# Longer DRAM rows, modulation columns of the first batch row on VectorE, and new instruction orders in an AdaLN retention block

## What was changed

The host lays out x, out, the projection weights and wmod so that each partition reads or writes rows of 2 KB and more. The columns sa and 1 + ca of batch row 0 are computed on VectorE from a transposed part of wmod (a new input, 512 KB) and silu(c[0]); the matmuls for all other columns come later, in one group, into another PSUM bank, from one load of the whole wmod (1.5 MB instead of 0.25 + 0.25 + 1 MB). Unit 0's modulated h is made in two halves, each signalled by itself, and its qk product is taken half by half. The warm-up matmuls go from 18 to 26 and the fill from 12 to 16. All orders are new.

```diff
-WARM = 18
+WARM = 26
...
     "PE": steps(
-        "0:cols 0:ht 0:fill.12 0:qk 0:vg 0:rows 0:qkt 0:cols.1 0:vg.1 0:sc 0:st 1:ht 0:o 0:o.1 1:qk 1:vg 0:yt "
-        "0:st.1 1:vg.1 0:had 0:proj 2:ht 1:qkt 1:st 0:had.1 0:had.2 0:had.3 2:qk 0:h2t 2:vg 1:sc 0:up 2:st 2:qkt "
...
+        "0:ht 0:fill.16 0:vg 0:qk 0:vg.1 1:ht 0:rows 0:qkt 0:cols 0:sc 0:st 1:qk 0:o 0:o.1 1:vg 0:had 0:st.1 "
+        "1:vg.1 0:yt 0:had.1 2:ht 1:qkt 0:proj 0:had.2 2:vg 2:qk 2:vg.1 0:h2t 0:had.3 3:ht 1:st 1:sc 0:up 2:qkt "
...
     "DVE": steps(
-        "0:stats 0:norm 0:cols 0:wqk 1:stats 0:hlo 1:norm 0:rope 0:qb 0:w13 0:cols.1 0:sc 0:sc.1 0:rows 0:st "
-        "2:stats 0:ss 1:hlo 0:ss.1 0:wo 0:y 0:y.1 1:rope 0:ytlo 0:st.1 2:norm 0:w13.1 0:w2 0:proj 2:hlo 0:w2.1 "
...
+        "0:stats 0:mul 0:norm 0:sum 1:stats 0:hlo 0:wqk 1:norm 0:rope 0:qb 1:hlo 2:stats 3:stats 0:sc 0:sc.1 0:st "
+        "1:rope 0:ss 0:cols 0:rows 0:ss.1 2:norm 0:y 0:y.1 0:wo 0:st.1 0:w2 0:ytlo 4:stats 2:hlo 0:proj 2:vlo "
...
     "ACT": steps(
-        "0:wqk 0:h 0:wvg 0:vg 0:rows 0:w13 0:qb 0:qkt 0:wo 0:vg.1 0:kspl 1:h 0:ss 0:ss.1 1:vg 0:yt 1:vg.1 0:w2 "
...
+        "0:wqk 0:wvg 0:h 0:vg 0:vg.1 0:silu 1:h 0:wo 0:qb 0:rows 0:qkt 0:kspl 0:w13 0:w13.1 0:ss 0:ss.1 1:vg 0:w2 "
...
-            sp.dma_start(c_sb[:], c_t).then_inc(in_c.sem, 16)
+            sp.dma_start(c_row[:], c_0.to_broadcast([P, D])).then_inc(in_crow.sem, 16)
             load_x(0)
-            for i in range(2):
-                sp.dma_start(wmod_sb[:, :, i * D:(i + 1) * D], wmod[:, :, i * D:(i + 1) * D]).then_inc(in_mod1[i].sem, 16)
+            sp.dma_start(wmod_t[:], wmod_cols).then_inc(in_wt.sem, 16)
+            sp.dma_start(raw_qk[:], w_qk).then_inc(in_wqk.sem, 16)
             sp.dma_start(ident[:], ident_in).then_inc(in_id.sem, 16)
-            sp.dma_start(raw_qkvg[:, :, 0:QK], w_qkvg[:, :, 0:QK]).then_inc(in_wqk.sem, 16)
-            sp.dma_start(raw_qkvg[:, :, QK:QK + VG], w_qkvg[:, :, QK:QK + VG]).then_inc(in_wvg.sem, 16)
+            sp.dma_start(raw_vg[:], w_vg).then_inc(in_wvg.sem, 16)
             sp.dma_start(trig_sb[:, 0], trig[:, 0]).then_inc(in_trig[0].sem, 16)
             load_x(1)
             sp.dma_start(raw_w2[:], w2).then_inc(in_w2.sem, 16)
+            sp.dma_start(c_sb[:], c_t).then_inc(in_c.sem, 16)
             sp.dma_start(cst[:], consts).then_inc(in_cst.sem, 16)
             sp.dma_start(trig_sb[:, 1], trig[:, 1]).then_inc(in_trig[1].sem, 16)
-            sp.dma_start(wmod_sb[:, :, 2 * D:6 * D], wmod[:, :, 2 * D:6 * D]).then_inc(in_mod2.sem, 16)
+            sp.dma_start(wmod_sb[:], wmod).then_inc(in_mod.sem, 16)
...
+                elif kind == "mul":
+                    dve.wait_ge(a_crow.sem, 1)
+                    dve.wait_ge(in_wt.sem, 16)
+                    dve.tensor_tensor(prod[:], wmod_t[:], c_row[:].unsqueeze(1).to_broadcast([P, 2 * KC, D]), ALU.mult
+                                      ).then_inc(d_prod.sem, 1)
+                elif kind == "sum":
+                    dve.wait_ge(d_prod.sem, 1)
+                    first = mod_cols[:, 0, 0:2].rearrange("p n h -> p (n h)")
+                    dve.reduce_sum(first, prod[:], AX.X).then_inc(d_sum.sem, 1)
+                    dve.wait_ge(d_sum.sem, 1)
+                    dve.tensor_scalar(mod_cols[:, 0, 1], mod_cols[:, 0, 1], 1.0, None, ALU.add).then_inc(d_cols0.sem, 1)
...
+                elif kind == "hlo" and u == 0:
+                    for kc in range(KC):
+                        dve.wait_ge(a_h0.sem, kc + 1)
+                        split(d_h0lo, h1_lo[:, kc], h32a[:, kc], h1_hi[:, kc])
...
+                elif kind == "h" and u == 0:
+                    act.wait_ge(t_ht.sem, 1)
+                    act.wait_ge(d_cols0.sem, 1)
+                    for kc in range(KC):
+                        act.activation(h32a[:, kc], pa[:, kc * UT:(kc + 1) * UT], ACT.Identity, bias=mod_cols[:, 0, 0, kc:kc + 1],
+                                       scale=mod_cols[:, 0, 1, kc:kc + 1]).then_inc(a_h0x.sem, 1)
+                        act.wait_ge(a_h0x.sem, kc + 1)
+                        act.activation(h1_hi[:, kc], h32a[:, kc], ACT.Copy).then_inc(a_h0.sem, 1)
```

More of the change, by code:

```diff
@@ L55 @@
     "SP": steps(
-        "0:rows 0:rows.1 0:rows.2 0:rows.3 1:qb 2:qb 3:qb 4:qb 5:qb 6:qb 0:out 7:qb 1:out 2:out 3:out 4:out 5:out "
+        "0:rows 0:rows.1 0:rows.2 0:rows.3 1:qb 2:qb 3:qb 0:out 4:qb 5:qb 1:out 6:qb 7:qb 2:out 3:out 4:out 5:out "
         "6:out 7:out"),
     "PE": steps(
[11 rows of a table removed]
-    "DVE": steps(
[14 rows of a table removed]
[11 rows of a table added]
+    "DVE": steps(
[14 rows of a table added]
         "7:up.3 7:hid.3 7:out"),
     "ACT": steps(
[11 rows of a table removed]
-    "POOL": steps(
[7 rows of a table removed]
[12 rows of a table added]
+    "POOL": steps(
[7 rows of a table added]
 }
@@ L117, in after, with adaln_block_kernel @@
         return (u - self.first) * self.per + k + 1
-def adaln_block_kernel(nc, x, c_t, w_qkvg, w_o, gnorm, w13, w2, wmod, ident_in, consts, trig, gate_dram, out):
+def adaln_block_kernel(nc, x, c_t, c_0, w_qk, w_vg, w_o, gnorm, w13, w2, wmod, wmod_cols, ident_in, consts, trig, gate_dram, out):
     with ExitStack() as ctx:
@@ L147, in adaln_block_kernel @@
         ss, vo, rso = (sb(n, [P, UNITS, 2, HEADS]) for n in ("ss", "vo", "rso"))
-        wqkvg_hi = sb("wqkvg_hi", [P, KC, QK + VG], F32R)
+        wqk_hi, wvg_hi = sb("wqk_hi", [P, KC, QK], F32R), sb("wvg_hi", [P, KC, VG], F32R)
         with ExitStack() as scope:
-            raw_qkvg = sb("raw_qkvg", [P, KC, QK + VG], scope=scope)
-        wqkvg_lo = sb("wqkvg_lo", [P, KC, QK + VG], F32R)
+            raw_qk, raw_vg = sb("raw_qk", [P, KC, QK], scope=scope), sb("raw_vg", [P, KC, VG], scope=scope)
+        wqk_lo, wvg_lo = sb("wqk_lo", [P, KC, QK], F32R), sb("wvg_lo", [P, KC, VG], F32R)
         wo_hi = sb("wo_hi", [P, KC, D], F32R)
@@ L180, in adaln_block_kernel @@
         qb = sb("qb", [P, 2, 2, 2, P], F32R)
+        with ExitStack() as scope:
+            wmod_t, prod = sb("wmod_t", [P, 2 * KC, D], scope=scope), sb("prod", [P, 2 * KC, D], scope=scope)
+            c_row = sb("c_row", [P, D], scope=scope)
         p32 = sb("p32", [P, 2, HEADS, P])
@@ L193, in adaln_block_kernel @@
         with ExitStack() as scope:
-            wmod_sb = sb("wmod_sb", [P, KC, 6 * D], scope=scope)
+            wmod_sb = sb("wmod_sb", [P, 6, KC, D], scope=scope)
         y_hi, y_lo = sb("y_hi", [P, KC, UT], F32R), sb("y_lo", [P, KC, UT], F32R)
@@ L209, in adaln_block_kernel @@
         in_x0 = [sem(f"in_x{u}") for u in range(2)]
-        in_xr, in_c, in_id, in_cst, in_mod2, in_wqk, in_wvg, in_wo, in_w2, in_gn = (
-            sem("in_" + n) for n in "xr c id cst mod2 wqk wvg wo w2 gn".split())
-        in_mod1 = [sem(f"in_mod1_{i}") for i in range(2)]
+        in_xr, in_c, in_crow, in_id, in_cst, in_wt, in_mod, in_wqk, in_wvg, in_wo, in_w2, in_gn = (
+            sem("in_" + n) for n in "xr c crow id cst wt mod wqk wvg wo w2 gn".split())
+        a_crow, d_prod, d_sum, d_cols0 = (sem(n) for n in "a_crow d_prod d_sum d_cols0".split())
         in_trig = [sem(f"in_trig{i}") for i in range(2)]
@@ L222, in adaln_block_kernel @@
         t_cols, t_rows, t_had = (sem(n) for n in "t_cols t_rows t_had".split())
-        d_st1, d_mv1, p_ve1, p_rs1, d_xn1, t_ht, a_h32, a_h1, d_h1lo = (
-            sem(n) for n in "d_st1 d_mv1 p_ve1 p_rs1 d_xn1 t_ht a_h32 a_h1 d_h1lo".split())
+        d_st1, d_mv1, p_ve1, p_rs1, d_xn1, t_ht = (
+            sem(n) for n in "d_st1 d_mv1 p_ve1 p_rs1 d_xn1 t_ht".split())
+        a_h32, a_h1, d_h1lo = (sem(n, 1, 1) for n in "a_h32 a_h1 d_h1lo".split())
+        a_h0x, a_h0, d_h0lo = (sem(n) for n in "a_h0x a_h0 d_h0lo".split())
         t_qk, d_rope, p_rope, t_qkt, a_qkt, a_k = (sem(n) for n in "t_qk d_rope p_rope t_qkt a_qkt a_k".split())
@@ L289, in load_x @@
             def load_x(u):
-                sp.dma_start(xres[:, u], x[u // 2, u % 2 * UT:(u % 2 + 1) * UT].rearrange("(t p) d -> p t d", p=P)
-                             ).then_inc(in_x0[u].sem, 16)
-            sp.dma_start(c_sb[:], c_t).then_inc(in_c.sem, 16)
+                sp.dma_start(xres[:, u], x[:, u]).then_inc(in_x0[u].sem, 16)
+            sp.dma_start(c_row[:], c_0.to_broadcast([P, D])).then_inc(in_crow.sem, 16)
             load_x(0)
-            for i in range(2):
-                sp.dma_start(wmod_sb[:, :, i * D:(i + 1) * D], wmod[:, :, i * D:(i + 1) * D]).then_inc(in_mod1[i].sem, 16)
+            sp.dma_start(wmod_t[:], wmod_cols).then_inc(in_wt.sem, 16)
+            sp.dma_start(raw_qk[:], w_qk).then_inc(in_wqk.sem, 16)
             sp.dma_start(ident[:], ident_in).then_inc(in_id.sem, 16)
-            sp.dma_start(raw_qkvg[:, :, 0:QK], w_qkvg[:, :, 0:QK]).then_inc(in_wqk.sem, 16)
-            sp.dma_start(raw_qkvg[:, :, QK:QK + VG], w_qkvg[:, :, QK:QK + VG]).then_inc(in_wvg.sem, 16)
+            sp.dma_start(raw_vg[:], w_vg).then_inc(in_wvg.sem, 16)
```

(111 more changed lines are left out.)

## The program it belongs to

```python
mod = (silu(c) @ wmod).reshape(4, 6, 1, 256)
sa, ca, ga, sb, cb, gb = (mod[:, i] for i in range(6))
ga, gb = sign(ga) * max(|ga|, 0.25), sign(gb) * max(|gb|, 0.25)
h = layernorm(x) * (1 + ca) + sa                 # x is 4 x 512 x 256
x = x + ga * retention(h, Wq, Wk, Wv, Wg, Wo, gnorm)   # 4 heads, rotary q and k, state over the tokens, gated
h = layernorm(x) * (1 + cb) + sb
x = x + gb * (fwht(silu(h @ W1.T) * (h @ W3.T)) @ W2.T)   # hidden 1024
```

## The kernel as it stood

| | |
|---|---|
| time, median of 3 runs | 272.59 us (271.57 to 273.45) |
| the profiled execution's own time | 272.81 us |
| its span in the profile | 270.7 us |
| mean granted TensorE clock | 0.974 |
| TensorE busy (matmul) | 254.2 us, 94% |
| VectorE busy | 170.4 us, 63% |
| ScalarE busy | 114.5 us, 42% |
| GpSimd busy | 137.1 us, 51% |
| DMA packets | 11614, of them under 512 B 1476, under 2 KB 9924 (cumulative) |

### Profiler output for the unedited kernel

One profiled execution on the slowest core, in us unless ns is written; L12 is line 12 of the kernel. 1 busy time (PEld: TensorE's weight loads), 2 busy tenths in 40 slices (PEclk: granted clock), 3 DMA queues, 4 the chain that ended last, 5 costly groups with the idle time before them and its releaser, 6 DMA issues.

```text
span 270.7 us, 5044 instructions
## 1 busy us (share of the span) xinstructions
PE 254.2 (94%) x1928; PEld 238.4 (88%) x1928; DVE 170.4 (63%) x342; ACT 114.5 (42%) x233; POOL 137.1 (51%) x158
## 2 busy tenths in 40 slices
PE   6689499799999899999999999999999999999995
PEld 6667486599989898999999899999999999998994
DVE  3366569897867766659574775555676647673322
ACT  2406226644446344546165506435335255224230
POOL 2079685444323733958145826632288536633432
PEclk9779869999999999999999999999999999999999
DMA  5999130000010001001000100003000410000102
GB/s 169 340 392 367 26 137 1 22 1 1 2 39 2 0 2 40 2 0 39 4 0 2 29 12 0 0 4 78 2 0 4 136 58 2 0 2 0 41 0 77
DMA packets 11614, 13.77 MB, mean 51 GB/s; under 512 B 1476, under 2 KB 9924, under 8 KB 11336
## 3 DMA queue, kind: packets, MB, share of 16 engines
q1 hardware_dynamic: 11592, 13.47, 15.4%
HBM read 9.65 MB, written 2.11 MB: 43 GB/s over the span
## 4 chain that ended last, share of the span: by engine, by line
PE 64%; DVE 11%; POOL 10%; DMA 6%; issue 3%; ACT 3%; SPq 2%; ACTq 0%; DVEq 0%
PE pu L369 24%; PE pacc L369 12%; PE pa L369 7%; PE pheads L369 6%; PE pb L369 3%; POOL rso L922 3%; PE pheads L376 3%; DMA xres<-x 2%; DMA gate_dram<-xn 2%; DVE yo L718 2%; POOL yo L968 2%; PE pheads L481 2%; PE pheads L520 2%; DVE xn L610 1%; POOL hid_lo L976 1%
## 5 line engine op out<-in xcount | busy, mean ns | idle before, releaser
L369 PE MATMUL pu<-h_hi,w_hi 128*128 128x256 f32 x256 | 73.4, 287 | 0.6 <-DVE h_lo L591 0.5
L369 PE MATMUL pu<-h_lo,w_hi 128*128 128x256 f32 x256 | 72.4, 283 | 0.0
L369 PE MATMUL pu<-h_hi,w_lo 128*128 128x256 f32 x256 | 72.4, 283 | 0.0
L976 POOL TENSOR_TENSOR hid_lo<-hid,hid_hi 128x512 fp32r<-128x512 f32 x31 | 41.5, 1344 | 41.0 <-ACT hid_hi L909 40.9
L369 PEld LDWEIGHTS pu<-h_hi,w_hi 128*128 128x128 f32 x256 | 49.0, 191 | 1.5 <-DVE h_lo L591 0.9
L369 PEld LDWEIGHTS pu<-h_lo,w_hi 128*128 128x128 f32 x256 | 49.0, 191 | 0.0
L369 PEld LDWEIGHTS pu<-h_hi,w_lo 128*128 128x128 f32 x256 | 49.0, 191 | 0.0
L904 ACT ACTIVATE silu<-pu 128x512 f32<-128x512 f32 x32 | 19.0, 594 | 45.3 <-PE pu L369 45.3
L757 DVE TENSOR_TENSOR hid<-silu,pu 128x512 f32<-128x512 f32 x32 | 21.8, 681 | 24.9 <-PE pu L369 15.5
L369 PE MATMUL pacc<-w_hi,hid_hi 128*128 128x256 f32 x120 | 35.4, 295 | 0.1
L369 PE MATMUL pacc<-w_hi,hid_lo 128*128 128x256 f32 x120 | 33.9, 283 | 0.0
(11 more groups left out here) (147 smaller groups left out, 604.5 us busy)
## 6 DMA issues: line engine op xcount, KB each, us to landing
raw<-w SPq DMA_DIRECT2D x4, 512.0 KB, 10.3
out<-xres SPq DMA_DIRECT2D x7, 256.0 KB, 2.4
xres<-x SPq DMA_DIRECT2D x1, 1536.0 KB, 14.5
qb<-qkt SPq DMA_DIRECT2D x24, 64.0 KB, 2.0
raw_w<-w SPq DMA_DIRECT2D x1, 1024.0 KB, 8.8
wmod_sb<-wmod SPq DMA_DIRECT2D x1, 1024.0 KB, 10.6
gates<-gate_dram SPq DMA_DIRECT2D x1, 1024.0 KB
xres<-x SPq DMA_DIRECT2D x2, 256.0 KB, 4.7
```

The costliest lines, as they stand in the source:

```text
L369: mm = pe.matmul(ps, a, c, start=start and n == 0, stop=stop and n == len(ops) - 1, skip_group_check=True)
L976: pool.tensor_tensor(hid_lo[:, k % 2], hid32[:, k % 2], hid_hi[:, k % 2].bitcast(F32), ALU.subtract).then_inc(p_hid.sem, 1)
```

## Measured

Change in run time: -2.7%.

The changed kernel takes 264.84 us (264.14 to 265.71, 4 runs) against 272.08 us (271.45 to 273.45, 4 runs). The ratio is 0.9729, 95% interval 0.9673 to 0.9784: 7.2 us faster, forecast 6.8.

The account below looks back on a forecast made before the run. TensorE was taken to bound the kernel from about 54 us on, so only the head could move: 272.6 - 3.3 (stall) - 2.0 (clock) - 1.5 (start) = 265.8 us, range 261.0 to 270.8.

Parts of the forecast that it names:

- The stall and the clock: First 54 us: TensorE's whole 3.3 us wait for the first retention state goes; 2.0 of 3.3 us clock loss (20-54 us) returns.
- The start: First 20 us: fewer, longer packets, no wait for modulation matmuls, h in halves; first useful matmul 1.5-2 us earlier, 1.5 us net.
- The later orders: From about 54 us on, where TensorE hardly idles: arithmetic only reordered, so later orders count for zero.
- The strongest way to the other side: Modulation load lands after 20 us, TensorE stalls before gate matmuls, low clock through unit 1, added waits: 274 us; no own chance.

## Afterwards

### Why the prediction was right in its time, and where it failed

The time moved from 272.1 to 264.8 us, and the main cause is the new instruction orders: put alone into the kernel before, with its old DRAM layout and its modulation columns on TensorE, they gave 265.66 us, 6.3 us of the gain. The forecast was 265.8 us, from three terms, all of them in the first 54 us: 3.3 us for a stall of TensorE, 2.0 us of clock, 1.5 us at the start. That the total fits is luck: in the two traces TensorE ended unit 0's third feed-forward piece, at 64.7 us instead of 67.5, only 2.8 us earlier, where 6.8 was forecast, and gained 4.2 us behind it, where nothing was.

- **The stall and the clock (5.3 us forecast).** The mechanism is right for the kernel before. VectorE's list had the gate rows, which wait for a DRAM round trip, ahead of the first retention state, and TensorE waited 3.3 us for that state. With only this one step moved back, the kernel before took 269.05 us instead of 271.97. So the stall, the clock behind it (0.53 from 31 to 38 us before, 1.00 in that run's profile) and what followed were worth 2.9 us together: of what the stall gave, 1.7 us went into a wait for unit 0's retention output and 0.7 us into one for unit 2's norm. The term was sized as if the next steps were ready. That the low clock goes with the stall is also seen in a run with the old start, whose clock was at its upper level ahead of the stall and at 0.57 from 31 to 38 us behind it. In the full change the stall is gone too, but the 2.0 us of clock did not come: the clock fell to 0.51 from 27 to 34 us, and its loss from 20 to 54 us, 3.3 us before, was 3.4 us. TensorE had been busy without a gap from 21.4 us to that fall; from 24.3 to 28.7 us it ran the 32 modulation matmuls of 4 columns each, which the profile counts as busy.

- **The start (1.5 us forecast).** This step failed. The first useful projection started at 15.99 us, 2.0 us later than before, and not 1.5 to 2 us earlier. Longer rows did not help: with x, output and weights back in their old layout the kernel took 264.43 us, the time of the full change. The first statistics of x began at 6.42 us instead of 3.89. The new broadcast row of c is now issued ahead of x; that this is the reason was not tested. The columns on VectorE then stood in the way of GpSimd, and GpSimd in theirs: the inverse root that took 0.70 to 0.72 us before took 1.73 us beside VectorE's product, and the add of 1.0 to two columns, which ended the chain in front of h, took 1.81 us beside GpSimd's split of the value and gate weights. What the layout, the columns, the halves and the longer warm-up bring together is 0.8 us between medians (265.66 to 264.84 us), with ranges that touch, and in the traces ScalarE's first feed-forward step began at 56.27 us without them and at 56.37 us with them. Not even its sign is shown.

- **The later orders (zero forecast).** This was the second failed step. The prediction took the part from 54 us on as bound by TensorE's work and not to be bettered by order. With the old orders put back from 118 us on, behind an undisturbed join, the kernel took 267.95 us against 264.84. In the traces that run needed 147.8 us from ScalarE's step of unit 2's second feed-forward piece to the end, and the full change 145.5: 2.3 us of the gain lie behind 118 us, and about 1.9 us of the 4.2 between 65 and 118 us. The idle time in the profile names only part of it (before, four waits of 1.5 us in all for the scaled retention outputs, one of 0.6 us for a norm). One of them can be followed in the chain. Before, at the last but one unit's second norm, VectorE takes the hidden product first and the norm then takes 2.61 us:

```profile
241.52 0.67 DVE hid L757
242.24 2.61 DVE xn L746 x2
244.89 0.66 PE pheads L376 x4
```

  while GpSimd splits two hidden blocks, one behind the other:

```profile
242.10 2.58 POOL L976 TENSOR_TENSOR hid_lo<-hid,hid_hi 128x512 fp32r<-128x512 f32 x2
```

  After, the norm comes ahead of the product, and GpSimd's one split starts when it is under way:

```profile
237.04 0.74 DVE L771 TENSOR_SCALAR xn<-xres,mv,rs 128x256 f32<-128x256 f32 x2 [1.17 <-POOL rs L959]
237.76 0.69 DVE L782 TENSOR_TENSOR hid<-silu,pu 128x512 f32<-128x512 f32 x1
```

- **The joins.** Half of a schedule did not bring half of the gain, because the old and the new lists do not fit where they meet. The old start with the new later orders took 272.57 us, no gain at all, with a 3.1 us wait and the clock at 0.57 from 71 to 75 us at the join; yet from the same ScalarE step to the end it needed the same 145.5 us as the full change. The new start with the old orders from 62 us on took 271.11 us, with 1.3 us of wait at the join.

The strongest way to the other side, that the larger modulation load lands after 20 us and TensorE stalls in front of the gate matmuls, did not happen: these matmuls began at 22.02 us, right behind the transposes. The low clock that it spoke of did come, but not behind a stall.

What stays open: why the start takes longer in some executions than in others. With the same orders up to 62 us, ScalarE's first feed-forward step began at 54.63 us in the trace of the run with the old orders behind it, and at 56.25 to 56.63 us in three others. That may also be why seven of that run's ten executions took about 271.1 us and three 269.4 to 269.7 us; only one of them has a trace. It was also not tried whether the start improves if the add of 1.0 is taken off VectorE.

### What to carry to other kernels

Look for a step that waits for a DRAM round trip in an engine's static list, and at what stands behind it: moving that one step gave 2.9 us of 272, and about half of the apparent stall and clock loss came back as the next waits. An engine that is 97% busy from 54 us on still gained 4 us there from order; its idle time in the profile fell by 2.3 us only. When orders are judged, change them for the whole run: half of a schedule measured 0 and 0.9 us, the whole 6.3 us. If only a part is changed, compare the traces from a step that lies well behind the join: that gave 145.5 us against 145.5 where the whole time of the run showed no gain. And check a total that fits against a step in the middle: here it fitted although the start gave less than half of what was forecast.

### What the runs showed of the hardware

VectorE and GpSimd hold each other up over whole instructions, even tiny ones. In the kernel after, VectorE's list at 9 to 16 us and, below it, GpSimd's:

```profile
10.32 1.21 DVE L649 TENSOR_REDUCE mod_cols<-prod 128x4 f32<-128x1024 f32 x1
11.56 1.81 DVE L651 TENSOR_SCALAR mod_cols<-mod_cols 128x2 f32<-128x2 f32 x1
```

```profile
7.90 1.73 POOL L959 TENSOR_TENSOR rs<-ve,mhalf 128x2 f32<-128x2 f32 x1
10.99 2.36 POOL L989 TENSOR_TENSOR wvg_lo<-raw_vg,wvg_hi 128x1024 fp32r<-128x1024 f32 x1 [1.35 <-ACT wvg_hi L823]
```

An add of two columns took 1.81 us and ended at 13.37 us, within 0.02 us of the end of GpSimd's split (10.99 + 2.36 = 13.35). The reduction in front of it, already under way when the split began, took 1.21 us for 512 times the input. The other way round, GpSimd's 128x2 product took 1.73 us beside VectorE's 128x1024 multiply. The Trainium skill, SBUF — State Buffer, section "SBUF: two separate sides", says that GpSimd and those VectorE instructions that need the shared port pair hold it as an exclusive lock, for a whole instruction, so that the loser is blocked and not slowed; the trace agrees, with the 1.81 us above.

The granted clock fell to the lower of its two levels (0.51 over 27 to 34 us) although TensorE showed no idle time from 21.4 us on; what it ran from 24.3 us on was 32 matmuls of 4 columns:

```profile
27.00:34.00 7.00, 7.00 (x31) 5.98 (x31) 3.57 (x12) 1.57 (x2) 4.64 (x5) 0.51 0.02 4
```

A busy TensorE is thus not always one that keeps its clock. That these matmuls were the cause was not tested by a run of its own. Two more runs with the same orders at the start, one with the old layout and one with the old orders from 62 us on, had a mean clock of 0.89 and 0.87 from 20 to 33 us, where the kernel after had 0.77, so how long the clock stays low varies.
